# One y sum per scan step on TensorE, one GpSimd pair addition less, and half of the values' low parts on GpSimd

## The diff under test

GpSimd adds only quarters 0 and 1. TensorE makes one sum per step, of that result and of quarters 2 and 3 by themselves: 26 products into one bank, in place of 10 and 8 into two. It stands behind the step's first value block, and y_mm counts once per step, which is what dBx waits for. ScalarE's copy is the whole result, and VectorE adds nothing. For the first half of the values of context tiles 0 to 6, ScalarE copies the PSUM bank a second time, in fp32 to SBUF (vf), and GpSimd subtracts from that; the bank is free after ScalarE's copy.

```diff
@@ -47,6 +47,11 @@
 KV_ORDER.insert(4 * CT + 1, (CT - 1, 3))
 KV_AT = {jb: n + 1 for n, jb in enumerate(KV_ORDER)}
 KV_FROM = 3
+
+
+def v_lows(j, blk):
+
+    return j + blk if j < CT - 1 else CT + 2 * (j - CT + 1) + blk
 
 
 def decoder_layer(nc, xT, pieces, wx, wdt, dtb, alog, dskip, qnw, knw, wa, wb,
...
@@ -107,6 +112,7 @@
         RA = Arena("RA", 54)
         pc = [RA.view(PIECES * 256, fp16).rearrange("p (k n) -> p k n", k=PIECES) for _ in range(2)]
         khl = [RA.view(DM, fp16).rearrange("p (h w d) -> p h w d", h=4, w=2) for _ in range(2)]
+        vf = RA.view(DM)
         RA.again()
         q = [RA.view(GRP * NT // 2, fp16).rearrange("p (h n) -> p h n", h=GRP) for _ in range(2)]
         sqq = RA.view(NT)
...
@@ -188,7 +194,7 @@
 
         sp_e = [spt[:, 0:HW], POG[:, :]]
         kvb = [PO[:, :], PG[:, :], PTT[:, 0:512], PTT[:, 0:512]]
-        yp = [PTT[:, 512 + 256 * k:768 + 256 * k].rearrange("p (t n) -> p t n", t=2) for k in range(2)]
+        yp = PTT[:, 512:768].rearrange("p (t n) -> p t n", t=2)
         dtp = [[PS[0][:, c * SX:(c + 1) * SX] for c in range(HC)],
                [PTT[:, c * SX:(c + 1) * SX] for c in range(HC)]]
         ptb = [PTT[:, 0:512], PTT[:, 512:1024]]
...
@@ -394,16 +400,21 @@
 
                 pool.wait_ge(bb_ld[c], 16 * (j // HC + 1))
                 if j >= 2:
-                    pool.wait_ge(S["y_mm"], 2 * (j - 2) + c // 2 + 1)
+                    pool.wait_ge(S["y_mm"], j - 1)
                 ub = u_s.unsqueeze(1).broadcast_to([P, NPC, SX])
                 pool.tensor_tensor(Wset[j % 2][c].rearrange("p (n t) -> p n t", n=NPC), Bb[:, c * NPC:(c + 1) * NPC, :],
                                    ub, ALU.mult).then_inc(S["dBx_ready"], 1)
 
-            def pair_add(j, pair):
+            def pair_add(j):
 
                 W = Wset[j % 2]
-                pool.wait_ge(S["g_ready"], NCH * j + 2 * pair + 2)
-                pool.tensor_tensor(W[2 * pair + 1], W[2 * pair + 1], W[2 * pair], ALU.add).then_inc(S["pair_added"], 1)
+                pool.wait_ge(S["g_ready"], NCH * j + 2)
+                pool.tensor_tensor(W[1], W[1], W[0], ALU.add).then_inc(S["pair_added"], 1)
+
+            def v_low(j):
+
+                pool.wait_ge(S["v_f"], j + 1)
+                pool.tensor_tensor(Vc[1][:, j, 0:512], vf, Vc[0][:, j, 0:512], ALU.subtract).then_inc(S["v_lo_p"], 1)
 
             def w_piece(s, i, c, free=None):
 
...
@@ -444,27 +455,26 @@
             u_of(1)
             ahead(1, 0)
             split(3)
-            pair_add(0, 0)
+            pair_add(0)
             split(4)
             ahead(1, 1, 2, 3)
             for j in range(1, STEPS):
-                pair_add(j - 1, 1)
                 if j < STEPS - 1:
                     u_of(j + 1)
                 ahead(j + 1, 0)
                 rk_of(j - 1)
                 ahead(j + 1, 1)
-                pair_add(j, 0)
+                v_low(j - 1)
+                pair_add(j)
                 if j == 2:
                     split(5)
                 if j == 6:
                     ln_rstd(0)
                 ahead(j + 1, 2, 3)
-            pair_add(STEPS - 1, 1)
             rk_of(CT - 1)
             ln_rstd(1)
             rk_of(CT)
-            pool.wait_ge(S["y_mm"], 2 * STEPS)
+            pool.wait_ge(S["y_mm"], STEPS)
             for c in range(HC):
                 w_piece(0, 0, c)
             for j in range(CT + 1, CT + TT):
...
@@ -586,8 +596,8 @@
 
             def y_evac(j):
                 b, i = j // HC, j % HC
-                act.wait_ge(S["y_mm"], 2 * j + 2)
-                act.activation(x1[:, 2 * b:2 * b + 2, i * P:(i + 1) * P], yp[0], ACT.Copy).then_inc(S["y_ev"], 1)
+                act.wait_ge(S["y_mm"], j + 1)
+                act.activation(x1[:, 2 * b:2 * b + 2, i * P:(i + 1) * P], yp, ACT.Copy).then_inc(S["r_ev"], 1)
 
             def x_skip(j):
                 b, i = j // HC, j % HC
...
@@ -620,6 +630,10 @@
                         act.wait_ge(S["split_v"], 10)
                         act.wait_ge(S["split_p"], 10)
                     ctx_v_high(r, 0)
+                    if r < CT - 1:
+                        if r:
+                            act.wait_ge(S["v_lo_p"], r)
+                        act.activation(vf, kvb[2], ACT.Copy).then_inc(S["v_f"], 1)
                 if at == 3 and 0 <= r < CT:
                     ctx_v_high(r, 1)
 
...
@@ -649,10 +663,10 @@
                     split_high(Q + 1)
                 if Q == 8:
                     split_high(5)
-                if c == 2:
+                if c == 3:
+                    if j:
+                        y_evac(j - 1)
                     x_skip(j)
-                if c == 3 and j:
-                    y_evac(j - 1)
                 ctx_kv(Q)
             act.wait_ge(S["xd_ready"], STEPS)
             xT_high(0, False)
...
@@ -849,12 +863,6 @@
             def ctx_v_low(j, blk):
                 v_low(j, blk, *[Vc[w][:, j, 512 * blk:512 * blk + 512] for w in range(2)], kvb[2 + blk])
 
-            def y_add(j):
-                b, i = j // HC, j % HC
-                part = x1[:, 2 * b:2 * b + 2, i * P:(i + 1) * P]
-                dve.wait_ge(S["y_ev"], j + 1)
-                dve.tensor_tensor(part, part, yp[1], ALU.add).then_inc(S["r_ev"], 1)
-
             def scan(j, c):
                 n = NCH * j + c
                 dve.wait_ge(S["dA_ready"], n + 1)
...
@@ -900,8 +908,6 @@
 
                 r, at = divmod(Q - KV_FROM - 2, 4)
                 if 0 <= r < CT:
-                    if at == 0:
-                        ctx_v_low(r, 0)
                     if at == 1:
                         k_low(r, 0, kvb[0])
                         k_low(r, 1, kvb[1])
...
@@ -917,8 +923,6 @@
                     splits(Q + 1)
                 if Q == 9:
                     both_splits(5)
-                if c == 3 and j:
-                    y_add(j - 1)
                 ctx_lows(Q)
                 if Q == 28:
                     apply_norm(0)
@@ -926,7 +930,6 @@
                     dve.wait_ge(S["r_ev"], HC + 1)
                     stats(0)
             xT_low(0)
-            y_add(STEPS - 1)
             dve.wait_ge(S["r_ev"], NB * HC + 1)
             stats(1)
             k_low(CT - 1, 0, kvb[0])
...
@@ -1124,21 +1127,20 @@
                         m += 1
                 last.then_inc(S["kv_mm"], 1)
 
-            def y_sum(j, pair):
+            def y_sum(j):
 
                 W = Wset[j % 2]
-                if pair == 0:
-                    pe.wait_ge(S["xd_ready"], j + 1)
-                    if j:
-                        pe.wait_ge(S["r_ev"], j + 1)
-                pe.wait_ge(S["pair_added"], 2 * j + pair + 1)
+                terms = [(k, n) for k in (1, 2, 3) for n in range(NPC)]
+                pe.wait_ge(S["xd_ready"], j + 1)
+                if j:
+                    pe.wait_ge(S["r_ev"], j + 1)
+                pe.wait_ge(S["pair_added"], j + 1)
+                pe.wait_ge(S["g_ready"], NCH * j + NCH)
                 for t in range(2):
-                    if pair == 0:
-                        pe.matmul(yp[0][:, t, :], xd[:, t * P:(t + 1) * P], ident[:, :], start=True, stop=False)
-                    for n in range(NPC):
+                    pe.matmul(yp[:, t, :], xd[:, t * P:(t + 1) * P], ident[:, :], start=True, stop=False)
+                    for k, n in terms:
                         at = n * SX + t * P
-                        last = pe.matmul(yp[pair][:, t, :], W[2 * pair + 1][:, at:at + P], ident[:, :],
-                                         start=(pair == 1 and n == 0), stop=(n == NPC - 1))
+                        last = pe.matmul(yp[:, t, :], W[k][:, at:at + P], ident[:, :], start=False, stop=((k, n) == terms[-1]))
                 last.then_inc(S["y_mm"], 1)
 
             pe.sem_inc(S["r_ev"], 1)
...
@@ -1148,8 +1150,10 @@
                 if blk < 2:
                     if r:
                         pe.wait_ge(S["k_lo"], 2 * r + blk - 1)
-                elif r or blk == 3:
-                    pe.wait_ge(S["v_lo"], 2 * r + blk - 2)
+                elif blk == 3 and r < CT - 1:
+                    pe.wait_ge(S["v_f"], r + 1)
+                elif r:
+                    pe.wait_ge(S["v_lo"], v_lows(r - 1, 1) if blk == 2 else v_lows(r, 0))
                 kv_block(r, blk, lambda a, c: pc[a][:, PC_C[r] + r, c * P:(c + 1) * P],
                          PC_K + 4 * blk if blk < 2 else PC_V + 4 * (blk - 2), kvb[blk])
 
...
@@ -1183,10 +1187,8 @@
             for Q in range(QUARTERS):
                 j, c = divmod(Q, NCH)
                 r, at = divmod(Q - KV_FROM, 4)
-                if c == 0 and j:
-                    if j == 1:
-                        pe.wait_ge(S["split_v"], 10)
-                    y_sum(j - 1, 0)
+                if c == 0 and j == 1:
+                    pe.wait_ge(S["split_v"], 10)
                 if r >= 0:
                     if at == 0:
                         if r in (0, HC):
...
@@ -1205,9 +1207,8 @@
```

(16 more changed lines are left out.)

## What the kernel has to compute

```python
def reference(x, ctx_4096, ...):
    x = _layernorm(x + ssm(x))                  # the stage of this study
    x = _layernorm(x + cross_attention(x, ctx)) # keys and values of ctx and x
    x = _layernorm(x + ffn(x))                  # top 2 of 8 experts

def ssm(x, A_log, D, x_proj_w, dt_proj_w, dt_proj_b):   # x: 2 x 256 x 512, 16 states
    A = -jnp.exp(A_log)
    xp = jnp.einsum('bld,rd->blr', x, x_proj_w)         # dt_in, B, C
    dt = jax.nn.softplus(jnp.einsum('blr,dr->bld', dt_in, dt_proj_w) + dt_proj_b)
    dA = jnp.exp(dt[..., None] * A)
    dBx = dt[..., None] * B[:, :, None, :] * x[..., None]
    h_t = dA_t * h_(t-1) + dBx_t
    y_t = sum over n of h_t[.., n] * C_t[.., n]
    return y + D * x

# cross attention: kv = concat([context (2 x 512 x 512), x]); k = rms_norm(kv @ Wk); v = kv @ Wv
```

## Where the time went without the edit

| | before |
|---|---|
| median of 3 runs | 817.36 us (814.48 to 819.73) |
| the profiled execution | 816.66 us, span 814.8 us |
| busy: PE, DVE, ACT, POOL | 734.9, 604.4, 474.3, 395.8 us |
| one scan (128 x 1024), one product with C | 2.29 us, 1.22 us |
| one value low part on DVE, one y addition | 0.68 us, 0.41 us |
| one 128 x 1024 addition, one 128 x 512 subtraction into fp16 on POOL | 2.36 us, 1.16 us |

### One profiled run, no edit

One profiled execution on the slowest core, in us unless ns is written; L12 is line 12 of the kernel. 1 busy time (PEld: TensorE's weight loads), 2 busy tenths in 40 slices (PEclk: granted clock), 3 DMA queues, 4 the chain that ended last, 5 costly groups with the idle time before them and its releaser, 6 DMA issues.

```text
span 814.8 us, 15408 instructions
## 1 busy us (share of the span) xinstructions
PE 734.9 (90%) x5448; PEld 452.3 (56%) x5448; DVE 604.4 (74%) x997; ACT 474.3 (58%) x1054; POOL 395.8 (49%) x347
## 2 busy tenths in 40 slices
PE   4578888889998999999999799999999998989995
PEld 2144444554455666766766566766666666544442
DVE  4987999984338877876976766976876868457665
ACT  4857686764547775774765664764756757223221
POOL 2799999944114334333531522531551444048881
PEclk8599999999999999999999899999999999999998
DMA  7702642116256896886885966984975987711311
GB/s 262 317 1 52 156 88 43 26 27 155 31 161 140 143 188 125 142 167 119 172 153 99 171 127 120 169 151 97 196 160 85 184 161 143 161 53 54 101 52 51
DMA packets 246457, 101.91 MB, mean 125 GB/s; under 512 B 230048, under 2 KB 230112, under 8 KB 245488
## 3 DMA queue, kind: packets, MB, share of 16 engines
q1 hardware_dynamic: 244432, 100.76, 58.1%
q10 hardware_dynamic: 1952, 0.19, 0.2%
HBM read 43.18 MB, written 1.11 MB: 54 GB/s over the span
## 4 chain that ended last, share of the span: by engine, by line
PE 46%; DVE 27%; issue 11%; POOL 7%; ACT 7%; DMA 2%; ACTq 1%; DVEq 0%; POOLq 0%
PE SR L1415 9%; PE POG L1273 9%; PE POG L1312 6%; DVE mx L976 6%; DVE SR L863 5%; PE POG L1249 5%; PE SR L1288 4%; PE SR L1123 3%; PE POG L1123 3%; POOL RB L399 3%; PE SR L1291 2%; PE POG L1259 2%; DVE RA L956 2%; DVE RB L956 2%; DVE RA L945 2%
## 5 line engine op out<-in xcount | busy, mean ns | idle before, releaser
L715 ACT ACTIVATE RB<-SR,negb,cq 128x768 f32<-128x768 f32 x128 | 126.9, 991 | 135.5 <-DVE negb L983 134.0
L477 POOL TENSOR_TENSOR cq<-ssq,half 128x4 f32<-128x4 f32 x32 | 32.4, 1014 | 270.2 <-DVE ssq L950 270.2
L418 POOL TENSOR_TENSOR RB<-RB 128x512 f16<-128x512 f32 x96 | 128.8, 1342 | 8.0
L976 DVE TENSOR_REDUCE mx<-SR 128x1 f32<-128x768 f32 x128 | 121.5, 949 | 6.1 <-PE SR L1291 6.1
L1288 PE MATMUL SR<-kTc,RA 128*128 (+1 forms) x384 | 105.7, 385 | 5.2 <-issue 4.2
L1312 PE MATMUL POG<-RA,RB 128*128 128x128 f16 x768 | 106.9, 221 | 0.0
L1312 PE MATMUL POG<-RA,Vc_hi 128*128 128x128 f16 x1024 | 94.0, 221 | 3.2 <-DVE RA L961 2.8
L1415 PE MATMUL SR<-RB 128*128 128x512 f16 x384 | 85.2, 384 | 2.8 <-DVE RB L890 1.7
L416 POOL TENSOR_SCALAR RB<-RB 128x512 f16<-128x512 f32 x96 | 76.2, 794 | 23.8 <-PE SR L1415 15.7
L1312 PEld LDWEIGHTS POG<-RA,Vc_hi 128*128 (+1 forms) x1024 | 74.5, 101 | 19.1 <-issue 3.8
L1249 PE MATMUL POG<-RB 128*128 128x512 f16 x360 | 82.6, 379 | 1.9 <-POOL RB L418 1.5
(11 more groups left out here) (148 smaller groups left out, 1282.8 us busy)
## 6 DMA issues: line engine op xcount, KB each, us to landing
RB<-wa SPq DMA_DIRECT2D x48, 256.0 KB, 4.2
RB<-wb SPq DMA_DIRECT2D x48, 256.0 KB, 4.0
RB<-scratch SPq DMA_DIRECT2D x16, 512.0 KB, 5.2
kTc<-pieces SPq DMA_DIRECT2D x4, 1024.0 KB, 8.6
RA<-be SPq DMA_DIRECT2D x1, 2048.0 KB, 7.8
RB<-xT SPq DMA_DIRECT2D x4, 256.0 KB, 3.8
Vc_hi<-pieces SPq DMA_DIRECT2D x1, 1024.0 KB, 17.7
RB<-pieces SPq DMA_DIRECT2D x1, 1024.0 KB, 19.6
```

The lines of the kernel that those rows point to most:

```text
L418: last = pool.tensor_tensor(w[1][:, c, :], f[:, c, :], w[0][:, c, :], ALU.subtract)
L715: act.activation(Pb[s % RING], ring(ph + s)[0], ACT.Exp, scale=cq[:, h, t:t + 1], bias=negb[:, s:s + 1], accum_out=lsum[:, s:s + 1]).then_ ...
L976: dve.reduce_max(mx[:, s:s + 1], ring(ph + s)[0], AX.X).then_inc(S["mx_done"], 1)
```

## Forecast, written ahead of the run

The prediction took a loop through GpSimd's wait for the whole y sum to bound the steps: six times 3.9 us (+23), about 1 and some 3 taken back, +1.8 at the stage's end, sum +21: 838 us, 8 in 10 between 827 and 846.

## Measured

The edit cost 3.2% of the run time.

| | before | after |
|---|---|---|
| median | 817.22 us | 843.56 us (840.22 to 845.54) |
| ratio to before | | 1.0325 (1.0302 to 1.0348) |
| profiled span | 814.8 us | 840.3 us |
| busy: PE, DVE, ACT, POOL | 734.9, 604.4, 474.3, 395.8 us | 754.9, 598.2, 477.0, 385.7 us |

The change made the kernel 26 us slower. VectorE and GpSimd do 6 and 10 us less work, as was meant, and the kernel is slower all the same. The page of after has two groups that show where: GpSimd's product sits idle until TensorE's y sum, and the key blocks sit idle until VectorE's low parts of the keys.

What follows compares the result with a forecast made beforehand.

Steps and rivals of the forecast that it cites:

- this wait and this path: GpSimd's next product waits for the whole y sum (T + 9.3), then rk, scaled keys, exponentials: T + 17.7.
- VectorE's gain: On VectorE, the y addition (0.41 us) and one low part (0.6 us) leave each step: about 16.4 us, from 17.4.
- The length of the loop: From one step's end through y sum, product, rk, keys, exponentials and last scan: 21.3 us a step, not 17.4.
- How many steps: Steps 1 to 6 have the wait: 6 x 3.9 = +23 us, before what other steps hide or give back.
- the step with the statistics: The step with one 1.3 us visit of the statistics on VectorE; it hides about 1 us of the growth.
- GpSimd's early steps and step 7: The first steps, where GpSimd binds, and step 7 give back some 3 us.
- The stage's end: Where TensorE binds, eight more products cost 8 x 0.22 = +1.8 us; later stages take over the sum in full.
- The other side: If the whole sum comes early enough, the key path keeps its slack, VectorE's 1.0 us a step counts: 811 us.

## Looking back

### Why the prediction was right, and where it was not

The outcome, 843.56 us against 817.22 us before, lay in the forecast range of 827 to 846, slower as forecast, 5.6 us above the forecast of 838.

**The main cause.** GpSimd runs its instructions in order, and the rk power (1/rms of the keys) stood behind the product of the next step, which may overwrite its buffer only after the y sum. The change made that wait last until one whole sum, behind a value block on TensorE: in steps 2 to 6 the product started 9.7 to 11.2 us after the step's first scan in place of 2.4 to 4.4 us. Behind rk stand the scaled keys, the step's last exponentials, the last scan and the next key blocks, and the next sum waits for those: a loop, 22.0 to 23.8 us a step in place of 17.4 to 18.9. With rk moved ahead of the waiting product, and the sum of the same length and in the same place, the product still started 8.9 to 9.0 us after the first scan, and the kernel took 816.88 us, 1.0002 of before (0.9988 to 1.0016). So the late product cost nothing by itself; what stood behind it did. The forecast had this wait and this path.

**VectorE's gain.** The forecast took 1.0 us off each VectorE-bound step, to about 16.4 us, for the y addition and one low part. Right: once rk was in front, the undisturbed steps took 16.5 us. In the change itself it is worth nothing, as VectorE waits 31.2 us for ScalarE's keys. With the low parts alone put back on VectorE the kernel took 843.03 us, the same as the change.

**The length of the loop.** The forecast followed the loop over the step's last exponentials and last scan and made it 21.3 us (its terms give 20.9, the rest is time between instructions). The path was right and so was the sum, as long as TensorE runs at its full clock: with idle time on TensorE filled with work that nobody uses, four of the steps were 21.2 us, and the kernel 835.05 us.

**The missed term: TensorE's clock.** The forecast had no term for the key blocks. At the full clock none was needed: they took 5.3 to 5.4 us before. In the change they took 6.6 to 8.2 us. TensorE idles for 4.3 to 4.4 us ahead of them, and in five of the six steps their first 2.5 to 5.8 us are at a granted clock of 0.50 or 0.51 (1.2 GHz; 0.62 over the first 3.4 us in the other), where before it had idled for at most 1.8 us ahead of these blocks and they ran at 0.98 to 1.00 (2.4 GHz). So the blocks end after the last scan, and the loop closes over them: 7.6 + 2.6 + 5.8 + product 2.4 + rk 2.0 + 1.2 for the first half of the scaled keys + 1.1 for its low parts = 22.7 us, and 0.2 between instructions. With blocks of 5.35 us that way round is 20.7 us (an estimate from these rows), shorter than the one over the last scan. Filling the idle time gave back 8.5 us, a third of the loss. The trace of the kernel before had a row for this term: in its step 2 a value block came after 2.4 us of idle time (80.64 us) and took 4.13 us in place of 2.75, at a granted clock of 0.50 from 83.0 to 85.1 us. The Trainium skill says this of the engine in "TensorE: Matmul & The Clock Gate", Part 1, What's actually happening: the default is the throttled clock, and activity releases it. This case's trace agrees: the granted clock was 0.50 from 156.1 to 161.6 us, after the idle time, and 1.00 from 161.7 us on, with TensorE busy all the while. The Trainium skill's figure for matmuls of 512 columns back to back at the low clock, 426.7 ns (same page, "Wait — 56ns, not 53.3ns?"), is also what the trace has: loads at 156.53, 156.96, 157.38 us.

**How many steps.** The forecast let six steps grow by 3.9 us each and took back about 1 us for the step with the statistics and 3 us for GpSimd's early steps and step 7. Five grew, by 3.8 to 6.0 us, together 24.4. The step with the statistics hid nothing: it grew by 4.9 us, and its neighbours by 4.6 and 5.2. Step 1 became 1.5 us shorter (24.6 to 23.2): GpSimd's own backlog kept rk as late before (61.9 us) as after (61.3 us). Step 7 gave back 0.6 us. At the last scan the stage was 22.9 us late, by the forecast 19. So the per-step cost was put too low and the number of steps too high, and it is luck that these two errors cancelled in part.

**The stage's end.** The forecast added 1.8 us for eight more products where TensorE binds. The last sum took 5.8 us in place of 4.0 us, as forecast, and the keys of x started at 208.99 in place of 184.05 us, 24.9 us later; the two spans differ by 25.5 us. The later stages took the delay over in full.

**The other side.** The forecast priced a kernel whose key path keeps its slack at 811 us. That price was 6 us too low: the kernel with rk in front is near to such a kernel and took 816.88 us. Its steps 4 to 6 gained 0.9 us each, as forecast. The rest was lost at three places. Steps 1 to 3 gained only 0.6 us together, as one of them waits 7.1 us for the keys' transposes, which stand in the DMA queue behind reloads that wait for GpSimd's products. VectorE's normalization in step 7 took 3.16 us in place of 0.99. And at the end TensorE starts the keys of x at 185.92 us against 184.05 before, though VectorE's last scan was 1.6 us earlier: the eight products took 1.8 us, and the key blocks 6.98 us in place of 5.30, at a granted clock of 0.76 over the stretch. All three are read from its trace; how much each of them costs was not tested.

### What to carry to other kernels

When a change merges two completions into one later one, follow the waiting instruction and then everything behind it in its engine's program: here the wait itself was harmless, and the small power behind it carried the loss. Work on the path that doesn't need the late result goes ahead of the instruction that does. When the new wait leaves TensorE idle, look at the granted clock of what runs after it, for those matmuls may cost more: here 13 ran in 5.5 us where 24 had taken 5.4.

### What the runs showed of the hardware that was not expected

More work on TensorE made the kernel faster: 34 useless matmuls a step (3.7 us) in an idle stretch brought 843.56 us down to 835.05 us, as the granted clock stayed at 1.00 over the step, while without them it was 0.50 for 5.5 us of one step and 2.5 us of the next. The length of the slow stretch differed from step to step (key blocks of 6.64, 6.68, 7.04, 7.56, 8.07 and 8.16 us) though the idle time ahead of them was about the same, 4.3 to 4.4 us. A shorter idle time was no safe sign either: with the y sum moved ahead of the value block, one group of key blocks came after 2.0 us of idle time and took 7.04 us, at a granted clock of 0.64 over its first 3.4 us, where in the kernel before one came after 1.8 us and took 5.34 us at 1.00.
